# Picking one tile of every fourth group by columns, 16 a round on each of two engines, in a graph attention layer

**Profile.** One profiled execution on the slowest core, in us unless ns is written; L12 is line 12 of the kernel. 1 busy time (PEld: TensorE's weight loads), 2 busy tenths in 40 slices (PEclk: granted clock), 3 DMA queues, 4 the chain that ended last, 5 costly groups with the idle time before them and its releaser, 6 DMA issues.

```text
span 982.2 us, 19068 instructions
## 1 busy us (share of the span) xinstructions
PE 730.1 (74%) x3455; PEld 413.0 (42%) x3455; DVE 755.1 (77%) x2903; ACT 586.8 (60%) x2374; POOL 724.6 (74%) x770
## 2 busy tenths in 40 slices
PE   5999877876777767777777777867677777787763
PEld 4755444433334333444433444434344334443433
DVE  4459999987778877779878778878787987565765
ACT  3476777765557665557655655756556665544522
POOL 6677777777777777777777777777777777777772
PEclk9999999999999899987998998998989997879885
DMA  9997555655555555554655555655555655555431
GB/s 225 322 242 200 158 155 156 162 152 141 140 144 154 141 152 150 143 140 136 172 141 141 143 152 143 170 152 137 152 148 141 160 163 138 159 142 161 118 82 47
DMA packets 123535, 151.61 MB, mean 154 GB/s; under 512 B 57490, under 2 KB 91476, under 8 KB 123406
## 3 DMA queue, kind: packets, MB, share of 16 engines
q0 software_dynamic: 36048, 73.31, 29.0%
q1 hardware_dynamic: 87088, 76.15, 27.8%
q10 hardware_dynamic: 272, 0.86, 0.3%
HBM read 140.25 MB, written 9.98 MB: 153 GB/s over the span
## 4 chain that ended last, share of the span: by engine, by line
POOL 49%; issue 29%; DMA 11%; DVE 7%; SPq 1%; PE 1%; DVEq 1%; ACT 0%; POOLq 0%
POOL kv L552 49%; DMA kv<-kv_table,src_idx 9%; DMA q_table<-node_stage 1%; DVE ps_last L839 1%; DVE node_stage L806 1%; DVE kq L832 1%; DMA w_all<-biases_in 1%; DVE node_stage L853 1%; DVE early_t L950 1%; SPq L445 0%; DVE stats L902 0%; DVEq L401 0%; DVE node_stage L898 0%; DVE node_stage L889 0%; PE ps_eq L1060 0%
## 5 line engine op out<-in xcount | busy, mean ns | idle before, releaser
L552 POOL DMA_INDIRECT kv<-kv_table,src_idx x730 | 692.6, 949 | 227.1 <-issue 216.8
L668 ACT ACTIVATE ps_last<-clipped 128x32 f32<-128x32 f32 x196 | 39.4, 201 | 290.8 <-DVE clipped L846 286.9
L1109 PE MATMUL ps_eq<-ea,w_all 128*96 128x512 f32 (+1 forms) x262 | 149.4, 654 | 73.6 <-DVE qe_t L814 71.9
L950 DVE COPY early_t<-x_t 97x1 f32 x1280 | 153.6, 154 | 51.0 <-issue 51.0
L1116 PE MATMUL ps_eq<-pick_t,q_win 128*96 128x512 f32 (+1 forms) x262 | 148.7, 652 | 34.5 <-ACT e_t L663 33.3
L643 ACT COPY early_t<-x_t 97x1 f32 x1280 | 136.2, 187 | 52.7 <-issue 52.7
L654 ACT ACTIVATE distance<-rel_bc,neg_part 80x512 bf16<-80x512 bf16 x196 | 139.8, 714 | 0.8 <-issue 0.8
L657 ACT ACTIVATE pick_t<-distance 80x512 f32<-80x512 bf16 x196 | 123.2, 629 | 6.2
L1151 PE MATMUL ps_qe_seg<-node_stage 128*104 128x80 f32 x784 | 95.7, 269 | 31.7 <-DVE acc_t L868 17.4
L1151 PE MATMUL ps_last<-node_stage 128*104 128x80 f32 x780 | 94.9, 268 | 30.1 <-DVE acc_t L868 19.6
L839 DVE TENSOR_REDUCE ps_last<-kq 128x32 f32<-128x384 f32 x196 | 107.4, 548 | 0.1
(11 more groups left out here) (97 smaller groups left out, 781.5 us busy)
## 6 DMA issues: line engine op xcount, KB each, us to landing
ea<-ea_t_in SPq DMA_DIRECT2D x196, 192.0 KB, 2.7
rel_bc<-rel_rows_dram SPq DMA_DIRECT2D x196, 80.0 KB
kv<-kv_table,src_idx POOLq DMA_INDIRECT x730
q_win<-q_table SPq DMA_DIRECT2D x196, 30.0 KB
kv_table<-node_stage SPq DMA_DIRECT2D x5, 576.0 KB, 6.0
x_t<-x_t_in SPq DMA_DIRECT2D x5, 480.0 KB, 13.0
node_stage<-x_rows_in SPq DMA_DIRECT2D x11, 192.0 KB, 3.7
out<-node_stage SPq DMA_DIRECT2D x11, 192.0 KB, 3.2
```

The source lines that it names most:

```text
L552: pool.indirect_dma_start(rows[0:n, :], None, table, bass.IndirectOffsetOnAxis(ap=src_idx[0:n, tile:tile + 1], axis=0)).then_inc(semaphore ...
L950: last = nc.vector.tensor_copy(early_t[:, local % 2, first + i:first + i + 1], x_t[:, bass.ds(node, 1)])
L1109: nc.tensor.matmul(ps_eq[2 * group % 3][0:DIM, 0:n], w_e, ea[:, slot, 0:n], start=True, stop=True).then_inc(e_e, 1)
```

**Old kernel.**

| what | value |
|---|---|
| time, median of 3 runs | 982.73 us (982.15 to 982.77) |
| the profiled execution: its time, its span | 984.14 us, 982.2 us |
| VectorE (DVE) busy | 755.1 us (77%) |
| TensorE (PE) busy | 730.1 us (74%) |
| GpSimd (POOL) busy | 724.6 us (74%) |
| ScalarE (ACT) busy | 586.8 us (60%) |
| 500 to 700 us: groups, gathers | 41, 160 |
| column copies on each of VectorE and ScalarE | 1280 |

**Computes.**

```python
K, Q, V = x @ Wk + bk, x @ Wq + bq, x @ Wv + bv      # 6250 nodes x 96 (8 heads x 12)
E = edge_attr @ We + be                              # 100000 edges x 96; src random, dst sorted
score = exp(clip((K[src] * Q[dst] / sqrt(12) * E).sum over each head, -5, 5))
wV, Z = segment_sum(V[src] * score, dst), segment_sum(score, dst)
out = layernorm(x + wV / (Z + 1e-6))                 # float32
```

**Modification.** 46 tiles, the last one of groups 12, 16, ... 192, are picked by columns in place of five whole groups (20 tiles). In each of 184 groups of the loop ScalarE and VectorE each copy 16 columns; four rounds make a tile, and two products in two successive groups turn it into K and V. VectorE loads the 16 registers and lowers the 16 addresses between the sum over heads and the weighing of V, and copies at the end of the group as before; ScalarE loads them after the distances of a later group and copies before the exponentials. Nine groups are early; GpSimd reads the path before the last of them and waits for the table after it.

```diff
-EARLY = 8
+EARLY = 9
-COLS_ACT, COLS_DVE = 8, 8
+COLS_ACT, COLS_DVE = 16, 16
+LOCAL_T = GROUP_TILES - 1
+PICK_FIRST, LOCAL_SETTLE, LOCAL_LEAD, STAGED = 2, 3, 3, 8
...
-            for group in range(EARLY):
-                ...
+            gather_early(range(EARLY - 1))
+            path = path_of(pool)
+            gather_early(range(EARLY - 1, EARLY))
             pool.wait_ge(l_src, 16)
-            all_tables_stored(pool)
-            path = path_of(pool)
             def windowed(streamed):
+                all_tables_stored(pool)
                 for group in range(EARLY, GROUPS):
-                    if group in LOCAL:
-                        continue
...
-                    for t in range(tiles_of(group)):
+                    for t in range(gathered_tiles(group)):
...
+            def columns(group):                       # VectorE
+                local, round_ = pick_round(group)
+                if local is None:
+                    return []
+                picked = columns_of(mybir.EngineType.DVE, local, PICK_ROUNDS * COLS_ACT + round_ * COLS_DVE, COLS_DVE)
+                for column in picked:
+                    dve.lower_ap(column)
+                return picked
...
+                for i, column in enumerate(picked):
+                    last = nc.vector.tensor_copy(staged(local, PICK_ROUNDS * COLS_ACT + round_ * COLS_DVE + i), column)
...
                         sum_heads(group - TURNED)
+                    load_bases(group - ADDED)
+                    picked = columns(group)
                     if WEIGHED <= group < GROUPS + WEIGHED:
                         weigh_v(group - WEIGHED)
...
-                    copy_columns(group)
+                    copy_columns(group, picked)
```

More of the change, by code:

```diff
@@ L81 @@
 GENERAL, WINDOWED, STREAMED = 0, 1, 2
-COLS_ACT, COLS_DVE = 8, 8
-LOCALS, LOCAL_FIRST, LOCAL_SETTLE, LOCAL_LEAD = 5, 8, 6, 10
-LOCAL_ROUNDS = GROUP // (COLS_ACT + COLS_DVE)
-PRODUCTS_AT = [LOCAL_FIRST + (i + 1) * LOCAL_ROUNDS + LOCAL_SETTLE for i in range(LOCALS)]
+COLS_ACT, COLS_DVE = 16, 16
+PICK_ROUNDS = P // (COLS_ACT + COLS_DVE)
+LOCAL_T = GROUP_TILES - 1
+PICK_FIRST, LOCAL_SETTLE, LOCAL_LEAD, STAGED = 2, 3, 3, 8
+LOCALS = (GROUPS - 2 - PICK_FIRST - PICK_ROUNDS - LOCAL_SETTLE - LOCAL_LEAD) // PICK_ROUNDS + 1
+PRODUCTS_AT = [PICK_FIRST + (i + 1) * PICK_ROUNDS + LOCAL_SETTLE for i in range(LOCALS)]
 LOCAL = [at + LOCAL_LEAD for at in PRODUCTS_AT]
@@ L104, in gathered_before, with gathered_tiles, pick_round @@
 def gathered_before(group):
-    return GROUP_TILES * (group - sum(g < group for g in LOCAL))
-def local_round(group):
-    local, round_ = divmod(group - LOCAL_FIRST, LOCAL_ROUNDS)
+    return GROUP_TILES * group - sum(g < group for g in LOCAL)
+def gathered_tiles(group):
+    return tiles_of(group) - (group in LOCAL)
+def pick_round(group):
+    local, round_ = divmod(group - PICK_FIRST, PICK_ROUNDS)
     return (local, round_) if 0 <= local < LOCALS else (None, None)
 def product_at(group):
-    return [(i, *divmod(group - at, 2)) for i, at in enumerate(PRODUCTS_AT) if 0 <= group - at < 2 * GROUP_TILES]
+    return [(i, group - at) for i, at in enumerate(PRODUCTS_AT) if 0 <= group - at < 2]
 def edges_in(tile):
@@ L165, in build @@
                for step in range(STREAMED_STEPS + 1))
-    assert LOCALS * (COLS_ACT + COLS_DVE) * LOCAL_ROUNDS == LOCALS * GROUP and EARLY <= LOCAL_FIRST
-    assert LOCAL_SETTLE >= TURNED + 2 and max(LOCAL) < GROUPS - 1 and min(LOCAL) >= KV_RING
-    assert LOCAL_LEAD + ADDED < KV_RING and LOCAL_LEAD > 2 * GROUP_TILES and LOCAL_SETTLE + 2 * GROUP_TILES < LOCAL_ROUNDS
+    assert PICK_ROUNDS * (COLS_ACT + COLS_DVE) == P and STAGED * P == 2 * GROUP
+    assert LOCAL_SETTLE >= TURNED + 1 and LOCAL_LEAD >= 2 and PICK_ROUNDS >= 2 and LOCAL_LEAD + ADDED < KV_RING
+    assert EARLY <= min(LOCAL) and max(LOCAL) < GROUPS - 1
+    assert STAGED * PICK_ROUNDS > 2 * PICK_ROUNDS + LOCAL_SETTLE + 2 * TURNED
     assert EA_RING == REL_RING == QWIN_RING and WINDOW <= P
@@ L208, in build @@
         early_t = sb("early_t", [DIM + 1, 2, GROUP], F32)
-        src_row = sb("src_row", [LOCALS, GROUP], I32)
+        src_row = sb("src_row", [LOCALS, P], I32)
         node_stage = sb("node_stage", [P, RING_TILES, KVQ], F32)
@@ L400, in columns_of, with staged @@
         def columns_of(engine, local, first, n):
-            return nc.values_load_multi_w_load_instructions(
+            nodes = nc.values_load_multi_w_load_instructions(
                 src_row[local:local + 1, first:first + n], engines=[engine], min_val=0, max_val=N_NODES - 1,
                 skip_runtime_bounds_check_because=NODES)[1]
+            return [x_t[:, bass.ds(node, 1)] for node in nodes]
+        def staged(local, first):
+            at = (local % STAGED) * P + first
+            return early_t[:].rearrange("p b e -> p (b e)")[:, at:at + 1]
         def all_tables_stored(eng):
@@ L535, in general @@
                 all_stored()
-            by_path(sp, path, windowed, general)
+            with sp.If(path == GENERAL):
+                general()
+            with sp.Else():
+                with sp.If(path == WINDOWED):
+                    windowed(False)
+                with sp.Else():
+                    windowed(True)
         @block.gpsimd
@@ L559, in room_for, with gather_early @@
                     pool.wait_ge(*landed(gathered - IN_FLIGHT))
+            def gather_early(groups):
+                for group in groups:
+                    for t in range(GROUP_TILES):
+                        room_for(group * GROUP_TILES + t)
+                        gather(kv[:, group, t, 0:DIM], x_rows, group, t, landing_of(group, t))
             pool.wait_ge(l_src_early, 16)
-            for group in range(EARLY):
-                for t in range(GROUP_TILES):
-                    room_for(group * GROUP_TILES + t)
-                    gather(kv[:, group, t, 0:DIM], x_rows, group, t, landing_of(group, t))
+            gather_early(range(EARLY - 1))
+            path = path_of(pool)
+            gather_early(range(EARLY - 1, EARLY))
             pool.wait_ge(l_src, 16)
-            all_tables_stored(pool)
-            path = path_of(pool)
             def windowed(streamed):
+                all_tables_stored(pool)
                 for group in range(EARLY, GROUPS):
-                    if group in LOCAL:
-                        continue
                     slot = group % KV_RING
@@ L632, in _, with copy_columns, distances @@
             path = path_of(act)
-            def copy_columns(group):
-                local, round_ = local_round(group)
+            def columns(group):
+                local, round_ = pick_round(group)
+                if local is None:
+                    return []
+                return columns_of(mybir.EngineType.Activation, local, round_ * COLS_ACT, COLS_ACT)
+            def copy_columns(group, picked):
+                local, round_ = pick_round(group)
                 if local is None:
                     return
[L639 to L643, removed]
+                if local >= STAGED and round_ == 0:
+                    act.wait_ge(n_kv, 2 * (local - STAGED + 1))
+                for i, column in enumerate(picked):
+                    last = nc.scalar.copy(staged(local, round_ * COLS_ACT + i), column)
                 last.then_inc(c_cols_act, 1)
-            def make_pick_t(group):
+            def distances(group):
                 n = tiles_of(group) * P
-                slot, b = group % REL_RING, group % 2
+                slot = group % REL_RING
                 act.wait_ge(e_rel[slot], 16 * (group // REL_RING + 1))
@@ L653, in make_pick_t @@
                     act.wait_ge(e_q, group - 2)
-                nc.scalar.activation(distance[:, b, 0:n], rel_bc[:, slot, 0:n], ACT.Abs,
+                nc.scalar.activation(distance[:, group % 2, 0:n], rel_bc[:, slot, 0:n], ACT.Abs,
                                      bias=neg_part[0:WINDOW, :]).then_inc(e_dist, 1)
+            def make_pick_t(group):
+                n = tiles_of(group) * P
                 act.wait_ge(e_dist, group + 1)
-                nc.scalar.activation(pick_t[0:WINDOW, group % 3, 0:n], distance[:, b, 0:n], ACT.Relu,
+                nc.scalar.activation(pick_t[0:WINDOW, group % 3, 0:n], distance[:, group % 2, 0:n], ACT.Relu,
                                      bias=1.0, scale=-1.0).then_inc(e_pt, 1)
@@ L698, in windowed @@
                 act.wait_ge(l_src_row, 16)
+                distances(0)
                 make_pick_t(0)
                 for group in range(TURNED + 1):
+                    distances(group + 1)
                     make_pick_t(group + 1)
@@ L704, in windowed @@
                     if group + TURNED + 2 < GROUPS:
+                        distances(group + TURNED + 2)
+                    picked = columns(group)
+                    if group + TURNED + 2 < GROUPS:
                         make_pick_t(group + TURNED + 2)
@@ L819, in times_keys @@
                 if group in LOCAL:
```

(48 more changed lines are left out.)

**Effect.** New time over old: 1.0797, so slower.

| | before | after |
|---|---|---|
| median of 8 runs | 982.18 us | 1060.64 us (1057.75 to 1062.65) |
| ratio | | 1.0797, 95% interval 1.0782 to 1.0812 |
| profiled execution: its time, its span | 984.14, 982.2 us | 1062.87, 1061.0 us |
| groups weighed by VectorE from 300 to 900 us | 123 | 117 |
| first product of VectorE in the loop, end of span | 61.26, 982.2 us | 67.67, 1061.0 us |

What follows compares the result with a forecast made beforehand. The prediction took VectorE to become the limit of the edge loop, at about 5.4 us a group over GpSimd's 4.7 us. 0.45 us more in 160 groups and 0.6 us in 24 made about 85 us: 1060 us, range 955 to 1100 us.

Steps and rivals of the forecast that it cites:

- The reason given: Edge loop: register work remaining on VectorE's queue makes its group longer than GpSimd's 4.7 us; chance of slower 0.64.
- VectorE's group: VectorE's time per group of the edge loop, forecast to grow from about 4.2 us to about 5.4 us.
- GpSimd's saving: Row gathers on GpSimd: 26 fewer at 1.25 us save 32 us; about 947 us if GpSimd stays the limit.
- the pause ahead of the table: GpSimd's pause before the first table gather: the ninth early group fills up to 4.9 us of it.
- The load: VectorE's queue, ahead of the weighing: loading sixteen registers takes 1.1 to 1.2 us, against 0.596 us for eight.
- The addresses: VectorE's queue, ahead of the weighing: sixteen address instructions at 0.046 us each take 0.74 us.
- The exposed part: Ahead of VectorE's weighing: of 1.9 us register work about 0.75 us is hidden, so 1.1 us a group is exposed.
- The copies: VectorE's column copies: with addresses ahead, sixteen take 1.2 us, 0.069 us apart, no more than eight with their gap.
- the pace before: Edge loop before the change: 4.88 us a group (41 groups in 200 us), some 160 groups from 120 to 900 us.
- the forecast 85 us: Whole edge loop: time added once VectorE limits it, 0.45 us in 160 groups and 0.6 us in 24.

**Why the prediction was right.**

The time was forecast at 1060 us, within 955 to 1100 us and slower with a chance of 0.64; it was 1060.64 us. The reason given holds: register work on VectorE's queue makes VectorE's group longer than GpSimd's. That the number came so near is luck, for some terms of the sum were off and made up for each other.

**The main cause.** VectorE has to load sixteen node numbers into registers and work out sixteen addresses in each of 184 groups, and its own queue does that work in order, 1.9 us a group. Only about 0.8 us of it runs beside the instructions ahead, the rest of the compare that picks each edge's node (0.48 us in all) and the sum over heads (0.55 us); the weighing of V then waits 1.19 us a group (204.7 us in 172 groups). Together with sixteen copies of 1.05 us that brings VectorE's group to 5.13 us (117 groups in 600 us), over the 4.70 us in which GpSimd issues 3.75 gathers at 1.25 us. With VectorE copying sixteen fixed columns, so with all the copies and without the register work, the kernel took 943.57 us, 117 us less. With all sixteen registers loaded, but one copy and with it one address instruction in place of sixteen and six, it took 943.61 us. It is the sum that passes GpSimd's pace: the copies alone don't, nor does the load alone. For the whole register work without copies that is only an estimate, 4.2 us a group.

**GpSimd's saving is real, but is not collected.** Forecast were 32 us for 26 gathers and up to 4.9 us for the pause ahead of the table, so 947 us if GpSimd set the end. The ninth early group did close the pause, from 4.86 to 0.30 us, and the two runs with all 46 tiles picked in which VectorE had room (fixed columns on VectorE, and one copy) came to 943.6 us. In the kernel as changed GpSimd waits 100.3 us for slots of its ring.

**The load.** Forecast at 1.1 to 1.2 us from a load of eight (0.596 us); it took 1.125 us.

**The addresses.** Forecast at 16 x 0.046 = 0.74 us; they came as 6 instructions of mostly 0.093 us, with pauses of 0.03 us between them: some 0.7 us from the end of the load to the end of the last. So the term came out, but by luck, as six longer instructions with pauses were not foreseen. The load of the window bases (four registers for the segment sums), 0.344 us in every fourth group, moved to the same place and was left out of the sum: 0.09 us a group. The exposed part, forecast at 1.1 us, was 1.19 us in the mean, and 1.08 us in a group without a load of bases.

**The copies.** Forecast 0.069 us apart and 1.2 us in all; they came 0.060 us apart ((1.05 - 0.144) / 15), 1.05 us. That the addresses ahead make them dense was right: worked out between the copies, with the load just ahead of them, they took 1.87 us and the kernel 1149.0 us (one run).

**The group and the sum.** VectorE's group was forecast at 5.4 us and took 5.13 us, and the pace before was taken as 4.88 us for 160 groups. That pace is true of 300 to 900 us (123 groups), but from 120 to 300 us VectorE had weighed 41 groups, one in 4.39 us, where after the change it weighed 36. From VectorE's first product to the end it is 920.9 us before and 993.3 us after: 4.70 and 5.07 us a group over all 196, or 72.4 us. Another 6.4 us is the later first product (67.67 against 61.26 us), which the forecast did not have. The two make the 78.8 us of the spans, near the forecast 85 us, though each group's extra was sized too high in the middle (0.45 us forecast, 5.13 - 4.88 = 0.25 us measured) and too low at the start (5.00 - 4.39 = 0.61 us).

The forecast's own sum doesn't close either: 5.4 less 4.88 us is 0.52 us a group, where 0.45 us for 160 groups and 0.6 us for 24 were used, and 85 us on 982.7 us is 1068 us, not 1060 us.

What the forecast missed is when the time is lost. Until 300 us the kernel before was held up little by gathers (15.3 us of waits from 120 to 300 us), so there all that VectorE's group grew by is lost time. That its early groups had given it the lead is likely, and not shown. VectorE had weighed 45 groups by 300 us after the change, 56 before; by 900 us 162 and 179. So 11 of the 17 groups that it was behind were lost in the first 300 us.

What delays the first product stays open: putting SyncE's branches back in their old order brought the window loads forward from 63.62 to 54.82 us, but a wait for gathered rows of 4.02 us took their place, and the time stayed at 1059.95 us.

**Other engines.** ScalarE has sixteen copies and a load of 1.05 us as well. Without its load and addresses the kernel took 1060.68 us, so they lie off the path.

**The amount is what matters.** The same change with eight columns a round took 972.85 us against 983.74 us before: its load of 0.607 us leaves 0.30 us a group exposed, and VectorE keeps waiting for gathers. It has 23 gathers more than the change, 23 x 1.25 = 29 us, and 943.6 + 29 = 972.6 us is the measured time but for 0.3 us: there GpSimd sets the end.

**What to carry to other kernels.**

Register loads and address arithmetic don't show as busy time, yet they take the engine's turn (here 1.9 us a group): add the rows of the queue to the group's sum before moving work to an engine that looks three quarters busy. Doing register work ahead pays for what the engine still has queued at that point, here 0.8 us, and the rest is idle time again; size a round so that its register work fits into that. A saving on the engine that sets the pace is worth no more than the room that the next one has left.

**What the runs showed of the hardware.**

- A load of registers from on-chip memory takes time by the register: on VectorE's queue 0.345 us for four, 0.596 us for eight and 1.125 us for sixteen, about 0.065 us for each further one. The Trainium skill, "Runtime: NRT & Kernel Launch", section Instruction fetch mechanics, gives about 200 ns a register for TENSOR_LOAD, which the page has load from HBM; these rows are of another source and a third of it.
- The instruction behind the register work did not start before it was done: the addresses end just before 604.1 us and the weighing starts at 604.12 us, 1.08 us after VectorE had run dry. The Trainium skill, "Advanced Engine Details and Errata", section Sequencer Loop, says that other engine instructions can be read and queued while a control instruction runs; in these rows the one behind the register work started only after it.
- Sixteen addresses lowered together took 6 instructions, some 0.7 us with the pauses between them; one in front of each copy took 0.046 us, 0.74 us for sixteen, and spread the copies from 0.060 to 0.115 us apart ((1.87 - 0.154) / 15).
